# A gated linear-attention and mixture-of-experts layer on one core: seven attention levels in place of eight, state products on four array tiles, and a reordered list of items

### What does this kernel compute?

```python
q, k, v = heads(xn @ Wq), heads(xn @ Wk), heads(xn @ Wv)
alpha = sigmoid(heads(xn @ Wa + ba))
k = k / max(norm(k), 1e-12)
def step(S, q_t, k_t, v_t, a_t):
    S = a_t[..., None] * S + k_t[..., None] * v_t[..., None, :]
    return S, einsum('bhji,bhj->bhi', S, q_t)
out = concat(scan(step)) @ Wo + residual
```

### What was edited?

- Level 0 goes. A level 0 of block size 1 multiplies the keys with the undecayed queries of the even tokens (32 columns), and level 1 of size 2 multiplies them with two sets of 32: the undecayed queries of the odd tokens, and the decayed second halves. So a half has seven steps, five merged levels with six masked copies of 128x512, and seven updates of each pair, as before.
- Undecayed queries have a place of their own in Z, even and odd tokens sorted by fours; Q0 goes.
- The products with the state, which put head h of either pair at partitions 64h, now put pair i of head h at partitions 64((h+i) mod 2); so row and column halves of the array form four combinations, not two.
- The items are spread anew. The transposes x and logits l of a group come two groups later at (0,0) and (0,2), rather than at (1,6) and (1,7) of the next; the gates a of pairs 2 and 3 come a half earlier.
- TensorE does the first item of a step between the products of the two pairs.
- On VectorE and GpSimd some work moves: states of the first half before the merge of (1,2), statistics of the coming input at (1,6).

The core of the diff (left out: buffer declarations, counting of semaphores, waits on ScalarE, masks):

```diff
-LEVELS = [0, 1, 2, 4, 8, 16, 32, 64]
+LEVELS = [1, 2, 4, 8, 16, 32, 64]
 BLOCKS = LEVELS.index(32)
 CB = 64
 NL = len(LEVELS)
 ZW = GT + P // 2
-MASK_AT = {1: CB}
+HC = CB // 2
...
+MERGES = BLOCKS + 1
+HEADS_OUT = [(4 * c + (3 if b else 0), 4 * c + (1 if b else 2)) for c in range(2) for b in range(2)]
...
+            RAW, Q, K = Z[:, :, 0, 0:GT], 1, 2
...
+            def raw_queries(p):
+
+
+                return Z[:, p, 0, 0:GT].rearrange("p (m two s) -> p m s two", two=2, s=2)
+
+            def of_fours(p, h, at, cols, first):
+
+
+                which = slice(0, 1) if first else slice(0, 2)
+                rows = Z[h * DH:(h + 1) * DH, p, which, at + cols.start:at + cols.stop]
+                return rows.rearrange("p x (m two s) -> p x m two s", two=2, s=2)[:, :, :, 0, :]
...
-            BESIDE = {(0, 0): [("r", -1, 2), ("r", -1, 3), ("w", -1, 2)],
-                      (0, 1): [("w", -1, 3), ("kv", -1, 1)],
-                      (0, 2): [("k", 0, 2), ("q", 0, 2), ("a", 0, 2)],
-                      (0, 3): [("f", -1, 1), ("k", 0, 3)],
-                      (0, 4): [("s", 0, 1), ("q", 0, 3), ("a", 0, 3)],
-                      (0, 5): [("o", -1, 0), ("v", 0, 0)],
-                      (0, 6): [("o", -1, 1), ("v", 0, 1)],
-                      (0, 7): [("t", 1, 0), ("v", 0, 2), ("v", 0, 3)],
-                      (1, 0): [("r", 0, 0), ("r", 0, 1), ("w", 0, 0)],
-                      (1, 1): [("w", 0, 1), ("kv", 0, 0)],
+            BESIDE = {(0, 0): [("x", -2, 0), ("r", -1, 2), ("r", -1, 3), ("w", -1, 2)],
+                      (0, 1): [("k", 0, 2), ("k", 0, 3), ("w", -1, 3)],
+                      (0, 2): [("kv", -1, 1), ("s", 0, 1), ("l", -2, 0)],
+                      (0, 3): [("q", 0, 2), ("v", 0, 0)],
+                      (0, 4): [("f", -1, 1), ("q", 0, 3), ("v", 0, 1)],
+                      (0, 5): [("o", -1, 0), ("v", 0, 2)],
+                      (0, 6): [("o", -1, 1), ("v", 0, 3), ("t", 1, 0)],
+                      (1, 0): [("r", 0, 0), ("r", 0, 1)],
+                      (1, 1): [("w", 0, 0), ("w", 0, 1), ("kv", 0, 0)],
                       (1, 2): [("k", 1, 0), ("a", 1, 0)],
-                      (1, 3): [("f", 0, 0), ("a", 1, 1)],
-                      (1, 4): [("q", 1, 0), ("k", 1, 1)],
-                      (1, 5): [("q", 1, 1), ("s", 1, 0)],
-                      (1, 6): [("x", -1, 0)],
-                      (1, 7): [("l", -1, 0)]}
+                      (1, 3): [("f", 0, 0), ("k", 1, 1)],
+                      (1, 4): [("q", 1, 0), ("s", 1, 0)],
+                      (1, 5): [("q", 1, 1), ("a", 1, 1)],
+                      (1, 6): [("a", 1, 2), ("a", 1, 3)]}
             STEPS = [(g, c, l) for g in range(NG) for c in range(2) for l in range(NL)]
-            LEADING = [(kind, 0, n) for kind, n in (("k", 0), ("k", 1), ("q", 0), ("q", 1), ("a", 0), ("a", 1), ("s", 0))]
-            TAILING = [("r", NG - 1, 2), ("r", NG - 1, 3), ("w", NG - 1, 2), ("w", NG - 1, 3), ("kv", NG - 1, 1), ("f", NG - 1, 1)]
+            LEADING = [(kind, 0, n) for kind, n in (("k", 0), ("a", 0), ("k", 1), ("q", 0), ("s", 0), ("q", 1), ("a", 1), ("a", 2), ("a", 3))]
+            TAILING = [("x", NG - 2, 0), ("r", NG - 1, 2), ("r", NG - 1, 3), ("w", NG - 1, 2), ("l", NG - 2, 0), ("w", NG - 1, 3),
+                       ("kv", NG - 1, 1), ("f", NG - 1, 1)]
...
+            bank_of = lambda g, c, l: L[(half(g, c) * NL + l) % 2]
...
-                        p, sz, bank = 2 * c + i, LEVELS[l], L[l % 2]
+                        p, sz, bank = 2 * c + i, LEVELS[l], bank_of(g, c, l)
                         if l == 0:
                             pe.wait_ge(s.act_evac, max(nth_taken["k", g, p], nth_taken["q", g, p]))
-                        elif l == 1:
-                            pe.wait_ge(s.q_one, g * NP_ + p + 1)
                         else:
                             pe.wait_ge(s.up, up(g, c, l - 1, i))
                         if l >= 2:
                             pe.wait_ge(s.merged, mg(g, c, l - 2))
-                        elif g or c:
+                        elif half(g, c):
                             pe.wait_ge(s.placed, pl(g, c - 1, l + BLOCKS))
                         for t in range(NT):
                             for b in range(0, P, CB if l < BLOCKS else 2 * sz):
                                 for h in range(2):
+                                    cols, n = slice(t * P + b, t * P + b + CB), (i * NT + t) * HC
                                     if l == 0:
-                                        cols = slice(t * P + b, t * P + b + CB)
-                                        out = bank[b:b + CB, h, (i * NT + t) * CB:(i * NT + t + 1) * CB]
-                                        last = nc.tensor.matmul(out, keys(p, h, cols), Q0[h * DH:(h + 1) * DH, i, cols], start=True, stop=True)
+                                        out = bank[b:b + CB, h, n:n + HC]
+                                        last = nc.tensor.matmul(out, keys(p, h, cols), of_fours(p, h, 0, cols, True), start=True, stop=True)
+                                    elif l == 1:
+                                        out = bank[b:b + CB, h, :].rearrange("p (x n) -> p x n", x=2)[:, :, n:n + HC]
+                                        last = nc.tensor.matmul(out, keys(p, h, cols), of_fours(p, h, 2, cols, False), start=True, stop=True)
                                     elif l < BLOCKS:
...
+                                at = (h + i) % 2 * DH
+                                last = nc.tensor.matmul(OB[h][at:at + DH, t * P:(t + 1) * P],
...
-                                    rows = slice(h * DH, (h + 1) * DH)
-                                    last = nc.tensor.matmul(OB[(i + h) % 2][rows, t * P:(t + 1) * P], S[rows, 2 * c + i, base + t, :],
+                                    rows, at = slice(h * DH, (h + 1) * DH), (h + i) % 2 * DH
+                                    last = nc.tensor.matmul(OB[h][at:at + DH, t * P:(t + 1) * P], S[rows, 2 * c + i, base + t, :],
...
-                        for i in range(2):
-                            level(g, c, l, i)
-                        for it in plan[g, c, l]:
+                        level(g, c, l, 0)
+                        for it in plan[g, c, l][:1]:
+                            beside(it)
+                        level(g, c, l, 1)
+                        for it in plan[g, c, l][1:]:
...
-                            last = nc.scalar.activation(Q0[:, n % 2, :], bank[:, :], ACT.Copy)
+                            if g:
+                                act.wait_ge(s.q_one, (g - 1) * NP_ + n + 1)
+                                act.wait_ge(s.lv_done, lv(g - 1, n // 2, 1, n % 2))
+                            last = nc.scalar.activation(raw_queries(n), bank[:, :].rearrange("p (m s two) -> p m s two", two=2, s=2), ACT.Copy)
...
-                        nc.gpsimd.tensor_tensor(Z[:, p, 0, 0:GT], Q0[:, p % 2, :], AL[:, p, :], ALU.mult).then_inc(s.q_one, 1)
+                        by_fours = lambda ap: ap.rearrange("p (m s two) -> p m s two", two=2, s=2)
+                        nc.gpsimd.tensor_tensor(by_fours(Z[:, p, Q, 0:GT]), raw_queries(p), by_fours(AL[:, p, :]), ALU.mult).then_inc(s.q_one, 1)
...
+                        key_norms(g, 1)
+                        gate_products(g, 1)
                         one_run(g, 2)
-                        key_norms(g, 1)
                         one_run(g, 3)
...
-                        if l > 1:
-                            v.wait_ge(s.t_ready, 7 * half(g, c) + l - 1)
+                        if l:
+                            v.wait_ge(s.t_ready, 7 * half(g, c) + l)
+                        else:
+                            v.wait_ge(s.q_one, g * NP_ + p + 1)
...
+                        if l < 2:
+                            out = AC[:, :, :, :, :].rearrange("p h j t (i two) -> p h (j t) i two", two=2)[:, :, :, :, l]
+                            got = bank[:, :, 0:2 * NT * HC].rearrange("p h (n i) -> p h n i", i=HC)
+                            mask = MASK[:, l * HC:(l + 1) * HC].unsqueeze(1).unsqueeze(1).broadcast_to([P, 2, 2 * NT, HC])
+                            nc.vector.copy_predicated(out, mask, got).then_inc(s.merged, 1)
...
+                    statistics(link, COMING, tile_of(1), s.in_stat)
                     for g, c, l in STEPS:
-                        if l:
-                            for i in range(2):
-                                update(g, c, l, i)
+                        for i in range(2):
+                            update(g, c, l, i)
+                        if (c, l) == (1, 2):
+                            states(g, 0)
+                        elif c == 0 and 4 <= l:
+                            scale_values(g, l - 4)
                         if l < BLOCKS:
                             merge(g, c, l)
-                        if (c, l) == (0, 0):
-                            statistics(link, COMING, tile_of(g + 1), s.in_stat)
-                        elif (c, l) == (0, 1) and g:
```

(103 more changed lines are left out.)

4 lines of the change are left out of this document (2 added, 2 removed).

### What did one profiled run look like?

One profiled execution on the slowest core, in us unless ns is written; L12 is line 12 of the kernel. 1 busy time (PEld: TensorE's weight loads), 2 busy tenths in 40 slices (PEclk: granted clock), 3 DMA queues, 4 the chain that ended last, 5 costly groups with the idle time before them and its releaser, 6 DMA issues. The chain is left out here.

```text
span 1539.0 us, 53209 instructions
## 1 busy us (share of the span) xinstructions
PE 1392.4 (90%) x22704; PEld 1133.2 (74%) x22704; DVE 1026.1 (67%) x2127; ACT 823.9 (54%) x1509; POOL 839.6 (55%) x934
## 2 busy tenths in 40 slices
PE   2899999999999999999999997679999999999997
PEld 1787877877877877877877877456777777777775
DVE  0677777767777677677767776776656556565654
ACT  3345455456456446455455455345666656566654
POOL 2645454445445445455445452545767676676765
PEclk9798998989988989998988998789999999999998
DMA  7000000000000000000000000000000000000000
GB/s 223 3 3 3 3 3 3 3 3 3 3 4 3 3 3 3 3 3 3 3 3 3 3 4 3 1 0 8 8 7 8 7 14 7 7 7 7 14 8 14
DMA packets 17702, 15.93 MB, mean 10 GB/s; under 512 B 2785, under 2 KB 14801, under 8 KB 17489
## 3 DMA queue, kind: packets, MB, share of 16 engines
q1 hardware_dynamic: 17488, 12.78, 2.9%
HBM read 8.58 MB, written 4.19 MB: 8 GB/s over the span
## 5 line engine op out<-in xcount | busy, mean ns | idle before, releaser
L1261 POOL TENSOR_TENSOR HGL<-HG,HGH 128x512 fp32r<-128x512 f32 x224 | 289.7, 1297 | 174.6 <-ACT HGH L1206 172.3
L885 DVE TENSOR_TENSOR Z<-Z,TT 128x512 f32<-128x512 f32 x384 | 304.2, 830 | 118.4 <-PE L L665 89.6
L903 DVE COPY_PREDICATED AC<-MASK,L 128x512 f32<-128x512 uint32 (+1 forms) x192 | 192.6, 1003 | 47.1 <-PE L L660 47.1
L1297 DVE TENSOR_TENSOR TU<-SG,U 128x512 f32<-128x512 f32 x176 | 119.9, 681 | 145.8 <-PE U L290 80.1
L665 PEld LDWEIGHTS L<-Z 64*64 64x64 f32 x10240 | 169.6, 137 | 51.3 <-issue 36.2
L1213 ACT ACTIVATE SG<-G 128x512 f32<-128x512 f32 x224 | 133.1, 594 | 115.6 <-PE G L290 115.5
L665 PE MATMUL L<-Z 64*64 64x32 f32 x10240 | 188.6, 222 | 6.7 <-DVE Z L885 5.8
L1206 ACT ACTIVATE HGH<-HG 128x512 fp32r<-128x512 f32 x224 | 140.8, 628 | 60.8 <-DVE HG L1301 56.6
L826 POOL TENSOR_TENSOR Z<-Q,AL 128x512 f32<-128x512 f32 x64 | 89.2, 1403 | 140.2 <-PE OB L701 101.9
L1301 DVE TENSOR_TENSOR HG<-TU,C 128x512 f32<-128x512 f32 x176 | 120.9, 687 | 6.0
L845 POOL TENSOR_TENSOR RN<-N,HALF 128x16 f32<-128x16 f32 x32 | 94.2, 2942 | 49.1 <-DVE N L908 49.1
(11 more groups left out here) (182 smaller groups left out, 3156.7 us busy)
## 6 DMA issues: line engine op xcount, KB each, us to landing
out<-X SPq DMA_DIRECT2D x16, 256.0 KB, 2.3
GUR<-in_L_ffn_w_gate SPq DMA_DIRECT2D x1, 704.0 KB, 17.7
GUR<-in_L_ffn_w_up SPq DMA_DIRECT2D x1, 704.0 KB, 6.8
WD<-in_L_ffn_w_down SPq DMA_DIRECT2D x1, 704.0 KB, 6.5
MASK<-const_masks SPq DMA_DIRECT2D x1, 280.0 KB, 3.3
X<-in_L_attn_x SPq DMA_DIRECT2D x1, 256.0 KB, 2.6
Z<-in_L_attn_Wq SPq DMA_DIRECT2D x1, 256.0 KB, 3.3
Z<-in_L_attn_Wk SPq DMA_DIRECT2D x1, 256.0 KB, 3.4
```

Source lines behind the costliest of these rows:

```text
L885: nc.vector.tensor_tensor(z, z, run, ALU.mult).then_inc(s.up, 1)
L903: nc.vector.copy_predicated(out, mask, got).then_inc(s.merged, 1)
L1261: nc.gpsimd.tensor_tensor(HGL[0:rows, n % RING, :], HG[0:rows, n % RING, :], HGH[0:rows, n % RING, :].bitcast(F32), ALU.subtract).then_inc ...
L1297: nc.vector.tensor_tensor(TU[:, n % 2, :], SG[:, n % 2, :], U[n % 2][:, :], ALU.mult).then_inc(s.tu_done, 1)
```

### How long did it take before?

| what | before |
| --- | --- |
| time, median of 3 runs | 1544.62 us |
| the profiled execution's own time | 1540.84 us |
| its span | 1539.0 us, granted TensorE clock 0.935 on the mean |
| busy over the span: TensorE, VectorE, ScalarE, GpSimd | 90%, 67%, 54%, 55% |
| VectorE updates, 128x512, gates from TT (L885) | 384, mean 830 ns |
| VectorE merges of 128x512 and of 128x1024 (L903) | 160, mean 945 ns; 32, mean 1298 ns |
| GpSimd query times gate (L826) | 64, mean 1403 ns |

### Faster or slower?

Slower: a run takes 10.3% more time than it did.

The changed kernel takes 1701.11 us (median of four runs, 1692.73 to 1703.91), against 1544.09 us of the kernel before in the same comparison: 1.103 times as long, with an interval of 1.1005 to 1.1056. That is slower by 157 us, or 9.8 us for each of the 16 groups.

A forecast was written before the change was run, and what follows sets the result against it. TensorE was taken to bound the attention stage. Savings of about 9 us of a 58 us group, less 4 given back, left 5, or 80 us in all; the last logits cost about 3, giving 1467 us (range 1428 to 1508).

The forecast's parts named there:

- The level that goes, and the state products: TensorE, each group: one 32-column level fewer in either half saves about 2.2 us; state products on four array-half combinations about 1.6 us.
- With their inputs made long before, both waits go: TensorE's waits for the x transposes (1.27 us) and the logits (0.92 us) vanish, saving 2.2 us a group.
- Behind these waits the clock is low, some 3 us: TensorE blocks after the x-transpose and logits waits run at a low clock; some 3 us a group counted as gain.
- VectorE as a near second bound, with TensorE waiting for its updates: VectorE needs 42.5 us a group against TensorE's about 49, and is first bound in the second half; 4 us given back.
- the tight update chain: VectorE updates, held by GpSimd's gate products, make TensorE wait over 9 us a group at low clock, ending near 1560 us.
- The masked copies shrink by about 0.35 us a half: VectorE's masked copies take about 0.35 us less in each half of a group.

### Why was the prediction wrong?

The forecast was 1467 us, 78 us faster; measured were 1701.11 us, 157 us slower.

**The main cause.** The change lets TensorE do an item (a projection, a transpose, an output product) between the level products of the two head pairs. Taking out this split alone takes out the loss: with both pairs' products put ahead of all items again, and everything else of the change kept, the kernel took 1543.89 us, 1.0026 times the kernel before (0.9997 to 1.0055). With the split in six of the 14 steps of a group it took 1627.20 us, and in the other eight 1629.28 us. The forecast had no term at all for the split and gave no reason to leave it out; that is the step that failed first. Its price depends on the rest of the order: with all splits kept, the kernel took 1638.45 us when two pieces of VectorE work were done earlier, and 1626.42 us when the x transposes and the logits were done later. The split in the old order of items was not run.

**What a split costs.** With all splits a group takes 68.4 us, with none 57.85 us. The 10.5 us between them come in three parts of about the same size (estimates):

- Longer blocks, about 3 us. At the high clock, 64 short products in one block start their successor after 1.06 us; two blocks of 32 take 0.60 us each. From such prices the seven levels of two halves are 14.2 us of a group in one piece and 16.0 us split; two output products rise by 0.18 us each, and 16 projections, which no longer stand next to each other, by about 1 us together. The neighbour makes the difference in the trace: the same 32 products take 0.49 us when other products on 64x64 tiles follow and 0.60 us between projections on the whole array. The Trainium skill, "TensorEngine Tiling (Array Packing)", section Tiling Modes, says that changing the tiling mode drains TensorE; the 0.49 and 0.60 us agree, and a split adds two such changes where its item uses the whole array. No run tells a drain from another cost of the change, such as the loading of weights. Two runs with all splits support the size of this part. With the VectorE work done earlier the clock was 0.88, no lower than without splits, and 5.9 us a group of the loss stayed, of which only 2.0 us were idle. With the x transposes and the logits later TensorE was idle for 5.0 us a group, as without splits, and 5.2 us a group of the loss stayed, of which the low clock (0.85 against 0.87) explains up to 1.9 us.
- Waits, about 3 us. Between 300 and 900 us TensorE is idle for 71 us with all splits and 53 us without, which is 8.1 and 5.1 us a group. The second pair's products come one item later, so VectorE's update of that pair comes later, and so does the work queued behind it that sets free the PSUM banks for TensorE's next items.
- Low clock, up to 4 us. The granted clock of the same 600 us is 0.83 with all splits and 0.87 without. With two levels, 1.2 and 2.4 GHz, this is about 23 and 15 us of a group at the lower one, and time there is worth up to half. In the trace the low stretches begin behind a wait or behind narrow products: 16 products of two columns, an idle time of 0.95 us and eight of eight columns were followed by 9 us in which projections took 0.63 us a matmul instead of 0.39 us. The Trainium skill, "TensorE: Matmul & The Clock Gate", section "A second HAM failure mode: psum-queue depth-cycling", tells of a kernel whose short idle times between groups of matmuls make the clock go down and up again. The traces here agree in part: 0.83 with 71 us idle of 600, 0.92 with 40 us in the kernel before, but 0.88 with 67 us where the VectorE work was done earlier. No run changed the clock by itself, so this part is read from the traces and not isolated; since that last run still lost 95 us against the kernel without splits, most of the loss does not need a lower clock.

How the second part arises is seen in VectorE's timeline of the changed kernel (start, duration, line, operation):

```profile
553.67 1.31 DVE L909 TENSOR_TENSOR Z<-Z,TT 128x512 f32<-128x512 f32 x2
554.89 1.23 DVE L965 SCALAR_TENSOR_TENSOR S<-S,TT,PJ 128x64 f32<-128x64 f32 x6
556.21 0.71 DVE L932 COPY_PREDICATED AC<-MASK,L 128x512 f32<-128x512 uint32 x1
```

TensorE has ended its second pair's product at 553.1 us and wants the bank of the key-value products at once. VectorE makes both updates first, then the six states that read the bank, and ends them at 556.12 us; TensorE goes on at 556.18 us, after 3.09 us. Without the split the same wait is 2.60 us. With the states moved ahead of these updates, and the key squares likewise, the changed kernel took 1638.45 us, so such waits, with the low clock behind them, are worth some 60 us, and the split keeps the rest.

**The level that goes, and the state products: right, and well sized.** Forecast were 2.2 and 1.6 us a group. Where the items come after both products, the levels cost 14.2 us a group by the prices at the high clock; those of the kernel before, ten at 1.07, two at 1.10, two at 1.08 and two at 0.68 us, add up to 16.4. The state products fall from 1.89 and 1.45 us to 1.01 and 0.79 us, 1.5 us a group. Without splits one of the two in each group falls into a stretch at the low clock and takes 1.90 or 1.46 us. In the changed kernel as it stands both mostly do and take 1.74 and 1.32 us, so that little of this gain is seen there.

**"With their inputs made long before, both waits go": wrong.** The input of the x transposes is made by ScalarE in the last step of the group before, and x was made the first item of the next step. ScalarE's timeline in the changed kernel:

```profile
574.39 1.24 ACT L773 ACTIVATE AL<-PJ,BA 128x512 f32<-128x512 f32 x2
575.53 1.64 ACT L429 ACTIVATE XH<-X,NBA,RSA 128x128 f32<-128x128 f32 x4
578.00 0.60 ACT L779 ACTIVATE XT<-PJ 128x512 f32<-128x512 f32 x1 [0.83 <-PE PJ L627]
```

ScalarE takes two gates first and normalises the input only from 575.53 to 577.17 us; TensorE, which wanted it at 575.38 us, starts the transposes at 577.32 us. That order stood in the changed kernel. With the x transposes moved half a group later, and the logits with them, their wait went and the changed kernel took 1626.42 us. The wait at the logits stayed too in the changed kernel, 0.95 us, now for a bank that VectorE's states release.

**"Behind these waits the clock is low, some 3 us": right as a reading, wrong as a gain.** The waits went from one place to others, and the clock did not rise: it was 0.92 between 300 and 900 us before, 0.87 with the new order without splits, 0.83 with the splits too.

**VectorE as a near second bound, with TensorE waiting for its updates: wrong.** It is busy for 41.24 of 68.38 us. TensorE does wait for VectorE, but not for updated queries and keys, so the tight update chain, which the forecast named as the strongest way to a loss, made hardly any of it: between 300 and 900 us the waits are 35 us behind the states S, 18 us for the x input, 11 us behind the values V and 7 us behind the key norms. Its updates are idle for 352.5 us before TensorE's products, against 118.4 us before. What counted was not how much VectorE has to do, but what stands in its queue ahead of a release.

**"The masked copies shrink by about 0.35 us a half": wrong, but small.** A half of the kernel before takes five copies of 945 ns and one of 1298 ns, 6.02 us. The changed kernel takes two of 1305 ns, for the new first levels, and four of 857 ns, 6.04 us.

**Why nothing is gained without the split either.** The level and the state products save 3.7 us a group; idle time rises from 40 to 53 us in 600, 3.9 to 5.1 us a group, and the clock falls from 0.92 to 0.87, about 9 to 15 us of a group at the lower level and so up to 2.9 us. Together these nearly cancel, as in the measured 57.85 us against 58.14 us.

What stays open: whether the seven levels in the old order of items would beat the kernel before. The one attempt, 1581.82 us, has a wait of 4 us a group for the x transposes, against 1.27 us in the kernel before, whose reason was not tested.

### What carries over to other kernels?

Before putting other work between two blocks of short matmuls, price the blocks from start to start by their neighbour: two halves with a different use of the array between them cost more than one whole. When an item takes a bank, look at what stands ahead of the bank's release in the releasing engine's queue, and not at that engine's busy share. A forecast that counts on a wait to vanish needs the place where its input is made and the place where it is taken, in steps.

### What did the runs show of the hardware that was not expected?

Thirty-two products of 64x32 on 64x64 tiles took 0.49 us from start to start ahead of others on 64x64 tiles, 0.60 us between projections on the whole array. Eight splits cost 5.3 us a group though TensorE was idle for only 1.1 us more; the granted clock was 0.85 against 0.87. The stretch of 16 products of two columns, 0.95 us of idle time and eight products of eight columns was followed by some 9 us at the low clock, though TensorE was busy for all but 0.95 us of that stretch. Without any idle time between them, in the kernel without splits, the same two kinds of product (1.95 and 1.20 us) were followed by some 6 us at the low clock. Not every such block is followed by the low clock: the other 16 products of two columns in the group of the changed kernel, with no wait behind them, have 32 products in 0.46 us after them.
